# Loading and splitting the shared expert's weights, b13 and x2t inside the attention steps of a cross-attention and mixture-of-experts kernel

## The chip, the core and the metric

One core of one Trainium2 chip runs the whole program in one launch. The metric is device microseconds of that launch, the median over several runs.

## What is computed

Two layers over x (4 batches of 1024 tokens, 256 wide, fp32):

```
x = x + xattn(layernorm(x), ctx, ctx, mask, Wq..Wo, bq..bo)   # 16 heads of 16, 77 keys a batch
x = x + ffn(layernorm(x))
  scores = softmax(xt @ gate_w.T); top 2 of 8 experts, weight w
  y += (silu(w*x @ w1[e].T + b1[e]) @ w2[e].T + b2[e]) * (w*x @ w3[e].T + b3[e])   for the 2 experts
  z  = (silu(xt @ sw1.T) * (xt @ sw2.T)) @ sw3.T                                   # shared expert, 512 wide
  x + y + z
```

A product of two fp32 matrices is made of three passes: each operand is split into a high part (rounded to the matmul's type) and a low part (the rest), and high*high, high*low and low*high are added up.

## The kernel before

The 4096 tokens are 8 groups (NG = 8) of 512, two groups a batch. The program is unrolled and has three stages.

**Attention steps**, s = -1 to 7. Step s runs the attention of group s (scores, softmax, probabilities times values, four tiles of 128 tokens), the rest of group s-1 (output projection, layernorm, x2T, gate, routing) and the front of group s+1 (layernorm, query projection). Every engine has a function `step` and runs its own part of it in program order. The keys are expanded per batch into `kbd`, the values into `vblk`, both made during the setup.

**Shared expert, groups 0 to 3**, with what is left of group 7 between its first products. PE runs `shared_up(g, i)` (x2t times sw1 and sw2, 12 matmuls of 512 columns), `shared_down(g, i)` (times sw3), ACT runs `silu`, DVE `gated` and `gated_low`. PE opens this stage with `raw_lo.wait(pe, 1)`, `shared_up(0, 0)`, `attn_T(7, 7)`, `shared_up(0, 1)`, `out_proj(7)`, and `raw_lo.wait(pe, 2)` stands ahead of `shared_down(0, 0)`. `shared_up(g, 0)` waits for the landing of x2t(g).

**Experts**, 71 tiles of 128 gathered rows, then the shared expert of groups 4 to 7 and the final sums.

Weights of the FFN come in as 11 raw pieces k: sw1, sw2, sw3 (k = 0, 1, 2), then experts 0 to 7 (k = 3 to 10). `load_raw(k)` (L456) puts piece k in one half of the double buffer `w_raw`, after piece k-2 has been split. `raw_high(k)` on ACT (L765) writes the high part to `sw_sb` or `we_sb`, `raw_low(k)` on DVE (L1107) the low part. Pieces 3 to 10 are split at places of the shared expert's stage that `split_at` gives; neither these nor their loads 5 to 10 are touched by the change.

x2t: each step stores x2T of group s-1 to DRAM (L431); the shared expert reads it back with `load_x2t` (L460). All these transfers are on SP's one queue, in the order of the program. Before, SP waits at the end of its steps for `s_done` of group 7 (all score products of the last group), because the destinations lie over the memory of the attention stage, in which `kbd` was laid out first. Then it loads pieces 0 and 1, waits until the store of x2t of group 6 has landed (`x2t_out.wait(sp, NG - 2)`), loads x2t(0), piece 2, x1(0), x2t(1), piece 3, b13 (L485, 2 MB, the expert biases on all partitions), piece 4.

ACT splits pieces 0 and 1 behind its last step, loads the Silu table, and splits piece 2 between `silu(0, 0)` and `silu(0, 1)`. DVE splits 0 and 1 in its last step between `route_pos` and the last `norm`, and piece 2 between `low(7, attnT)` and `gated(0, 1)`.

Other names of the prediction: `probs_V` (L1437), `attn_T` and `xn2_T` (transposes, L1353), `x1_stats` (L1040 adds the residual, then layernorm statistics), `scale_shift` on POOL (L592 to L597, the layernorm's scale and shift), `normalise` on ACT (L714), `norm` on DVE (L1026, L1030), `probT_tile` on ACT (L707), `scatter` on POOL (L624).

Of the kernel before, what the change touches and what calls it, by code (L numbers as in the profile page):

```python
# [6 lines left out]
F32R = mybir.dt.float32r  # L7
# [82 lines left out]
def xattn_ffn_kernel(nc, x, ctxT, mask, mask_rows, wq, wk, wv, wo, bq, bk, bv, bo, gate, w13, w2, b13, b2,  # L90
# [7 lines left out]
    with ExitStack() as ctx:  # L98
# [16 lines left out]
        def sb1(name, shape, dt=F32):  # L115
            return sb(name, shape, dt, ph1)

        kbd = sb1("kbd", [P, B, 2, DC, HH * SK], F32R)  # L120
# [4 lines left out]
        wk_sb = sb1("wk_sb", [P, DC, D])  # L125
        wv_sb = sb1("wv_sb", [P, DC, D])
        ctx_sb = sb1("ctx_sb", [P, DC, B, SK])
        wq_sb = sb1("wq_sb", [P, 2, DC, D], F32R)
        bq_sb = sb1("bq_sb", [P, DC])
        bk_sb = sb1("bk_sb", [P, DC])  # L130
        bv_sb = sb1("bv_sb", [P, D])
        mask_i = sb1("mask_i", [P, B, SK], I32)
# [14 lines left out]
        kT = sb1("kT", [P, DC, B, SK])  # L147
        khi = sb1("khi", [P, DC, B, SK], F32R)
        klo = sb1("klo", [P, DC, B, SK], F32R)
        vblk = sb1("vblk", [P, B, NCH, VN])  # L150
        vb = sb1("vb", [SK, B, D])
        vaug = sb1("vaug", [SK, B, H, VW])
        xa = sb1("xa", [P, TT, D])
        xn = sb1("xn", [P, TT, D])
        st1 = sb1("st1", [P, TT, 6])
# [69 lines left out]
        def sb2(name, shape, dt=F32):  # L225
            return sb(name, shape, dt, ph2)

        with ExitStack() as raw:
            w_raw = sb("w_raw", [P, 2, WE], F32, raw)
        b2_sb = sb2("b2_sb", [P, E, D])  # L230
        ph2.enter_context(nc.sbuf_tensor("raw_rest", [P, 2 * WE - E * D], F32))
        b13_sb = sb2("b13_sb", [P, E, 2 * HID])
        sw_sb = sb2("sw_sb", [P, 2, 3, DC * I2], F32R)
        x2t_sb = sb2("x2t_sb", [P, 2, 2, DC, GT], F32R)
        x1_sb = sb2("x1_sb", [P, TT, D])
        zx = sb2("zx", [P, TT, D])

# [106 lines left out]
        def steps(body):  # L344

            body(-1, False, False, True)
            body(0, False, True, True)
            body(1, True, True, True)  # L350

        def split_at(g, i):

# [52 lines left out]
        def _(sp):  # L406
            def load_x(g):
                sp.dma_start(xa[:, :, :], x_g[g]).then_inc(x_in.sem, 16)

            def load_xr(g):  # L410
                sp.dma_start(xr[:, :, :], x_g[g]).then_inc(xr_in.sem, 16)

            sp.dma_start(wk_sb[:, :, :], wk).then_inc(s_wk, 16)
            sp.dma_start(ctx_sb[:, :, :, :], ctxT).then_inc(s_wk, 16)
            load_x(0)
            sp.dma_start(cst[:, :], consts).then_inc(s_cst, 16)
            sp.dma_start(wq_raw[:, :, :], wq).then_inc(s_wqo, 16)
            sp.dma_start(wv_sb[:, :, :], wv).then_inc(s_wv, 16)
            sp.dma_start(wo_raw[:, :, :], wo).then_inc(s_wqo, 16)
            sp.dma_start(gate_raw[:, :, :], gate).then_inc(s_wqo, 16)  # L420
            load_xr(0)

            def step(s, ffn, att, front):
                if ffn:
                    x1_ok.wait(sp, s - 1)
                    sp.dma_start(x1_g[s - 1], x1[:, :, :]).then_inc(x1_out.sem, 16)
                if ffn and att:
                    load_xr(s)
                if ffn:
                    x2T_lo.wait(sp, s - 1)  # L430
                    sp.dma_start(x2t_d[s - 1], f32(x2T[:, :, :, :]).rearrange("p h c t -> p (h c t)")  # L431
                                 ).then_inc(x2t_out.sem, 16)
                if front and not (isinstance(s, int) and s + 2 >= NG):
                    xn_ok.wait(sp, s + 1)
                    load_x(s + 2)


            steps(step)
            for s in range(2, NG - 2):
                step(s, True, True, True)  # L440
            step(NG - 2, True, True, True)
            step(NG - 1, True, True, False)


            def load_raw(k):
                j = k % 2
                raw_lo.wait(sp, k - 2)
                if k < NW:
                    w, n = (sw1, sw2, sw3)[k].rearrange("p c n -> p (c n)"), DC * I2
                    parts = ((w_raw[:, j, 0:n // 2], w[:, 0:n // 2]), (w_raw[:, j, n // 2:n], w[:, n // 2:n]))  # L450
                else:
                    e = k - NW
                    parts = ((w_raw[:, j, 0:W13], w13[e].rearrange("p c n -> p (c n)")),
                             (w_raw[:, j, W13:WE], w2[e].rearrange("p c n -> p (c n)")))
                for to, w in parts:
                    sp.dma_start(to, w).then_inc(raw_in[j].sem, 16)  # L456

            def load_x2t(g):
                x2t_in.wait(sp, g - 1)
                sp.dma_start(f32(x2t_sb[:, bass.ds(g % 2, 1)]).rearrange("p a h c t -> p (a h c t)"),  # L460
                             x2t_d[bass.ds(g, 1)].rearrange("a p n -> p (a n)")).then_inc(x2t_in.sem, 16)

            def load_x1(g):
                sp.dma_start(x1_sb[:, :, :], x1_g[bass.ds(g, 1)].rearrange("a p t d -> p (a t) d")).then_inc(x1_in.sem, 16)

# [3 lines left out]
            def load_xs(t, j):  # L469
# [1 line left out]
                sp.dma_start(xs[:, j, :], xs_d[bass.ds(row, P), :]).then_inc(xs_in[j].sem, 16)  # L471

            s_done.wait(sp, NG - 1)
            load_raw(0)
            load_raw(1)
            x2t_out.wait(sp, NG - 2)
            load_x2t(0)
            load_raw(2)
            x1_out.wait(sp, NG - 2)
            load_x1(0)  # L480
            x1_ok.wait(sp, NG - 1)
            sp.dma_start(x1_g[NG - 1], x1[:, :, :]).then_inc(x1_out.sem, 16)
            load_x2t(1)
            load_raw(3)
            sp.dma_start(b13_sb[:, :, :], b13.partition_broadcast(P)).then_inc(s_b13, 16)  # L485
            x2T_lo.wait(sp, NG - 1)
            sp.dma_start(x2t_d[NG - 1], f32(x2T[:, :, :, :]).rearrange("p h c t -> p (h c t)")
                         ).then_inc(x2t_out.sem, 16)
            load_raw(4)
            for g in range(NB):  # L490
                if g == NB - 1:
                    rows_ready(sp)
# [79 lines left out]
        def _(pool):  # L572
# [73 lines left out]
                        kbd_blocks(b)  # L646

            steps(step)
            for s in range(2, NG - 1):
                step(s, True, True, True)  # L650
            step(NG - 1, True, True, False)
            scale_shift(NG - 1, mv2, ve2, ng2, rs2, nm2, ln2_mv, ln2_ve, ln2_rs, ln2_nm, xn2_ok)
            scatter(NG - 2)
            scatter(NG - 1)
# [34 lines left out]
        def _(act):  # L689
# [77 lines left out]
            def step(s, ffn, att, front):  # L767
# [3 lines left out]
                if att:  # L771
                    exp_tile(s, 0)
                    if behind:
                        scale_rows(s - 2, (0,))
                    probT_tile(s, 0, (0,))
                    if behind:
                        scale_rows(s - 2, (1,))
                    probT_tile(s, 0, (1, 2))
                    exp_tile(s, 1)
                    if behind:  # L780
                        scale_rows(s - 2, (2,))
                    probT_tile(s, 1, (0,))
# [19 lines left out]
                    probT_tile(s, 2, (0, 1))  # L802
                if ffn:
                    gate_out(s - 1)
                if att:
                    probT_tile(s, 2, (2,))
                if front:
# [14 lines left out]
                        nc.scalar.activation(qT[:, HI, c, :], GB[c][:, :], ACT.Identity,  # L822
                                             bias=bq_sb[:, c:c + 1]).then_inc(q_hi.sem, 1)
            steps(step)
            for s in range(2, NG - 1):
                step(s, True, True, True)
            step(NG - 1, True, True, False)


            def silu(g, i, split=None):  # L830
# [9 lines left out]
                if split is not None:  # L840
                    raw_high(split)

            raw_high(0)
            raw_high(1)
            nc.scalar.preload_act_table(ACT.Silu)
            pv_done.wait(act, NG - 1)
            silu(0, 0)
            high(NG - 1, attnT, GB, aT_done, aT_hi)
            raw_high(2)
            silu(0, 1)  # L850
            scale_rows(NG - 2, (0, 1, 2, 3))
            x2T_done.wait(act, NG - 2)
# [45 lines left out]
        def _(dve):  # L898
# [214 lines left out]
            def step(s, ffn, att, front):  # L1113
# [8 lines left out]
                if ffn:  # L1122
                    x1_stats(s - 1)
                elif att:
                    value_blocks(1, GB)
                if att:
                    norm(s, 0)
                    softmax(s, 2)
# [24 lines left out]
                    norm(s, 2)  # L1153
                if ffn:
                    route_weights(s - 1)
                    route_pos(s - 1, RKB)
                if att and not front:
                    raw_low(0)
                    raw_low(1)
                if front:  # L1160
                    for c in range(DC):
                        q_hi.wait(dve, s + 1, c)
# [14 lines left out]
            nc.vector.tensor_copy(tri_b[:, :], cst[:, C_TRI:C_TRI + P]).then_inc(s_dve0, 1)  # L1177
            chain[0] += 1
            steps(step)
            for s in range(2, NG - 1):  # L1180
                step(s, True, True, True)
            step(NG - 1, True, True, False)


            def table_parts():
# [47 lines left out]
            gated(0, 0)  # L1233
            gated_low(0, 0)
            low(NG - 1, attnT, GB, aT_hi, aT_lo)
            raw_low(2)
            gated(0, 1)
            gated_low(0, 1)
            x1_stats(NG - 1)
# [109 lines left out]
        def _(pe):  # L1349
# [209 lines left out]
            pe.wait_ge(s_pool0, 7)  # L1559
            pe.wait_ge(s_dve0, 1)  # L1560
            steps(step)
            for s in range(2, NG - 1):
                step(s, True, True, True)
            step(NG - 1, True, True, False)


            def shared_up(g, i):
# [179 lines left out]
```

## Time and profile before

| what | value |
|---|---|
| median of 3 runs | 668.56 us (668.32 to 668.81) |
| profiled execution, its own time | 665.46 us |
| its span, first to last instruction | 663.3 us |
| PE matmul busy | 607.2 us (92%) |
| PE weight load busy | 537.8 us (81%) |
| DVE / ACT / POOL busy | 488.9 (74%) / 309.6 (47%) / 225.2 us (34%) |
| moved by DMA | 93.74 MB, mean 141 GB/s |

The span begins at 0 us; the last product of the attention steps ends near 302 us and the experts begin near 398 us. Time stamps are us from the span's start.

### The profile page before, as it was taken

Reading aid. Unit: us, or ns where it says so; the run is one execution under the profiler, and the core shown is the slowest. Engines: PE = TensorE matmul, PEld = TensorE weight load, DVE = VectorE, ACT = ScalarE, POOL = GpSimd, SP = SyncE. Lnnn points to the kernel's source line nnn. Section 1 sums busy time; section 2 is a strip of 40 time slices with the busy share of each in tenths; the row PEclk is TensorE's granted clock in tenths of the full one; section 3 lists DMA queues with packets and bytes.
Section 4 is the critical chain, followed back from the end, with each engine's and each line's share of the span. In section 5 each row is a group of like instructions: output and inputs, shape, how many; then the busy total and the mean of one; then the engine's idle time right before and its main releaser. Section 6 shows DMA issues by size and latency. Waiting matters only on the chain.

```text
span 663.3 us, 13550 instructions
## 1 busy us (share of the span) xinstructions
PE 607.2 (92%) x4000; PEld 537.8 (81%) x4000; DVE 488.9 (74%) x1180; ACT 309.6 (47%) x631; POOL 225.2 (34%) x337
## 2 busy tenths in 40 slices
PE   5799999999999999996889989999999999999994
PEld 3599888888889888895778777888888888878884
DVE  4975878787777878773557667788888788856665
ACT  2244556657575748474664343334344333422221
POOL 3019020716152525361328302444444444430000
PEclk9798999999999899997989989999999999999999
DMA  7101222423232313156696775333333333338984
GB/s 258 32 2 32 65 96 64 148 77 141 84 129 85 131 55 124 56 161 221 225 351 214 277 258 201 100 98 105 105 100 96 98 112 98 97 125 283 318 285 147
DMA packets 58793, 93.74 MB, mean 141 GB/s; under 512 B 5768, under 2 KB 48008, under 8 KB 56424
## 3 DMA queue, kind: packets, MB, share of 16 engines
q1 hardware_dynamic: 50784, 72.55, 33.5%
q0 software_dynamic: 7136, 19.96, 8.3%
q8 instruction: 33, 0.54, 0.4%
q10 hardware_dynamic: 808, 0.42, 0.3%
q14 instruction: 32, 0.26, 0.1%
HBM read 54.09 MB, written 38.83 MB: 140 GB/s over the span
## 4 chain that ended last, share of the span: by engine, by line
PE 48%; DVE 16%; DMA 14%; ACT 9%; issue 8%; POOL 3%; SPq 1%; DVEq 0%; POOLq 0%; ACTq 0%
PE ps L1360 33%; PE ps L1437 6%; DMA ys_scratch<-ye,yidx 6%; DMA xs<-xs_scratch 4%; PE ps L1426 3%; DVE prob L1009 3%; DMA w_raw<-in_w 2%; ACT xn L714 2%; DVE st L909 2%; DVE mx L1002 2%; PE ps L1634 1%; PE ps L1353 1%; PE ps L1386 1%; DVE attnT L925 1%; DVE gf L1216 1%
## 5 line engine op out<-in xcount | busy, mean ns | idle before, releaser
L1360 PE MATMUL ps<-we_sb,xsT 128*128 x426 | 110.4, 394 | 0.0
L680 POOL DMA_INDIRECT ys_scratch<-ye,yidx x71 | 69.6, 980 | 110.0 <-DMA ys_scratch<-ye,yidx 81.5
L1360 PE MATMUL ps<-x2t_sb,sw_sb 128*128 (+1 forms) x384 | 96.8, 403 | 4.8 <-DMA x2t_sb<-x2t_scratch 4.8
L1360 PEld LDWEIGHTS ps<-x2t_sb,sw_sb 128*128 128x128 f32 x384 | 72.7, 196 | 19.1 <-issue 5.0
L1360 PEld LDWEIGHTS ps<-we_sb,xsT 128*128 128x128 f32 x426 | 75.2, 188 | 12.4
L1437 PE MATMUL ps<-vblk,probT 128*128 128x102 f32 x640 | 79.6, 280 | 0.0
L1437 PEld LDWEIGHTS ps<-vblk,probT 128*128 128x128 f32 x640 | 77.6, 197 | 1.4
L872 ACT ACTIVATE hT<-ps 128x256 fp32r<-128x256 f32 x71 | 27.3, 384 | 106.1 <-PE ps L1657 106.1
L707 ACT ACTIVATE probT<-ps 128x512 f32<-128x512 f32 (+1 forms) x96 | 47.3, 520 | 62.0 <-PE ps L1426 61.8
L624 POOL DMA_INDIRECT xs_scratch<-scaled,posi x64 | 66.5, 1039 | 23.7 <-issue 16.8
L1360 PE MATMUL ps<-kbd,qT 128*128 128x308 f32 (+2 forms) x384 | 68.4, 324 | 1.4 <-DVE prob L1009 0.9
L1360 PE MATMUL ps<-we_sb,hT 128*128 x426 | 68.4, 296 | 0.3 <-DVE hT L1287 0.3
L1281 DVE TENSOR_TENSOR hb<-ps,b_sb 128x512 f32<-128x512 f32 x71 | 49.1, 692 | 25.3 <-PE ps L1360 25.3
L592 POOL TENSOR_SCALAR ve<-mv 128x4 f32<-128x4 f32 x16 | 3.6, 227 | 182.8 <-DVE mv L914 182.7
L1360 PEld LDWEIGHTS ps<-sw_sb,gs 128*128 128x128 f32 x384 | 51.1, 197 | 14.5 <-DVE gs L1221 7.9
L1360 PE MATMUL ps<-sw_sb,gs 128*128 128x256 f32 x384 | 53.8, 291 | 9.9 <-DVE gs L1221 9.8
L1360 PEld LDWEIGHTS ps<-kbd,qT 128*128 128x128 f32 x384 | 55.9, 190 | 8.3 <-DVE prob L1009 6.5
L1360 PEld LDWEIGHTS ps<-we_sb,hT 128*128 128x128 f32 x426 | 55.3, 189 | 0.5 <-issue 0.5
L1002 DVE TENSOR_REDUCE mx<-ps 128x6 f32<-128x462 f32 (+1 forms) x96 | 53.3, 575 | 1.3 <-PE ps L1360 0.3
L1009 DVE TENSOR_TENSOR prob<-ps,mx 128x462 f32<-128x462 f32 (+1 forms) x96 | 52.5, 573 | 0.0
L1426 PE MATMUL ps<-cst,prob 128*128 128x128 f32 x320 | 46.9, 277 | 3.8 <-ACT probT L707 2.0
L1216 DVE TENSOR_TENSOR gf<-ga,ps 128x512 f32<-128x512 f32 x32 | 21.9, 683 | 35.0 <-ACT ga L833 35.0
(154 smaller groups left out, 1032.5 us busy)
## 6 DMA issues: line engine op xcount, KB each, us to landing
xs<-xs_scratch SPq DMA_DIRECT2D x71, 130.0 KB, 2.1
x2t_scratch<-x2T SPq DMA_DIRECT2D x8, 1024.0 KB
x2t_sb<-x2t_scratch SPq DMA_DIRECT2D x8, 1024.0 KB
xa<-in_x SPq DMA_DIRECT2D x8, 512.0 KB, 4.0
xr<-in_x SPq DMA_DIRECT2D x8, 512.0 KB, 4.8
x_scratch<-x SPq DMA_DIRECT2D x8, 512.0 KB, 3.2
x_sb<-x_scratch SPq DMA_DIRECT2D x8, 512.0 KB, 5.6
w_raw<-in_w SPq DMA_DIRECT2D x8, 512.0 KB, 4.4
```

The costliest lines, as they stand in the source:

```text
L624: pool.indirect_dma_start(xs_d, bass.IndirectOffsetOnAxis(posi[:, i:i + 1], 0), scaled[:, g % 2, i, :], None,).then_inc(scat.sem, 16)
L680: pool.indirect_dma_start(ys_d, bass.IndirectOffsetOnAxis(yidx[:, j:j + 1], 0), ye[:, j, :], None).then_inc(y_out[j].sem, 16)
L707: nc.scalar.activation(probT[:, 4 * j:4 * j + n, :], PTB[(3 * t + j) % 2][:, 0:n * P].rearrange("p (c t) -> p c t", t=P), ACT.Copy).then_i ...
L714: last = nc.scalar.activation(dst[:, t, :], src[:, t, :], ACT.Identity, bias=nm[:, t:t + 1], scale=rs[:, t:t + 1])
L872: nc.scalar.activation(hT[:, (j + 1) % 2, HI], ps[4 + (j + 1) % 2][:, 0:HID].rearrange("p (c t) -> p c t", t=P), ACT.Copy).then_inc(hT_hi. ...
L1002: nc.vector.reduce_max(mx[:, h0:h1], SB[j][:, 0:(h1 - h0) * SK].rearrange("p (h k) -> p h k", k=SK), axis=AX).then_inc(mx_done.sem, 1)
L1009: nc.vector.tensor_tensor(pr[:, h0:h1, :], SB[j][:, 0:(h1 - h0) * SK].rearrange("p (h k) -> p h k", k=SK), mx[:, h0:h1].unsqueeze(2).broad ...
L1216: nc.vector.tensor_tensor(gf[:, i % 2, :], ga[:, i % 2, :], ps[2 * (i % 2) + 1][:, :], ALU.mult).then_inc(gf_ok.sem, 1)
L1281: nc.vector.tensor_tensor(hb[:, j, :], ps[2 + j % 2][:, :], b13_sb[:, e, :].rearrange("p a n -> p (a n)"), ALU.add).then_inc(hb_ok.sem, 1)
L1360: ins = nc.tensor.matmul(o, lhsT(a), rhs(b), start=first and n == 0, stop=last and n == len(PASSES) - 1, **kw)
L1426: last = nc.tensor.transpose(PTB[(3 * t + j) % 2][:, (ch % 4) * P:(ch % 4 + 1) * P], prob[:, t % 2, ch * P:(ch + 1) * P], ident)
L1437: last = nc.tensor.matmul(PVB[:, c0:c0 + VN], probT[:, ch, :], vblk[:, b, ch, :].rearrange("p a n -> p (a n)"), start=(ch == 0), stop=(ch ...
```

## The change

Memory: the tensors that are used in the setup alone are laid out first, then `kbd`, `wq_sb`, `bq_sb`, `vblk`; in the second stage `sw_sb`, `x2t_sb`, `b13_sb` come first and then `w_raw`. So `sw_sb` and `x2t_sb` lie over setup tensors, `b13_sb` over the keys of batches 0 and 1, `w_raw` over those of batches 1 and 2.

SP: b13, x2t(0) and x2t(1) are loaded in step 4, pieces 0 and 1 in step 5, piece 2 in step 6, pieces 3 and 4 in step 7. Splits: piece 0 early in step 6, piece 1 late in step 6, piece 2 early in step 7. The loops over the steps are written as one.

```diff
+EARLY_SPLIT = {6: 0, 7: 2}
+LATE_SPLIT = {6: 1}
+KBD_UP = 96
...
-        kbd = sb1("kbd", [P, B, 2, DC, HH * SK], F32R)
...
         vaug = sb1("vaug", [SK, B, H, VW])
+        sb1("kbd_up", [P, KBD_UP])
+        kbd = sb1("kbd", [P, B, 2, DC, HH * SK], F32R)
+        wq_sb = sb1("wq_sb", [P, 2, DC, D], F32R)
+        bq_sb = sb1("bq_sb", [P, DC])
+        vblk = sb1("vblk", [P, B, NCH, VN])
...
+        sw_sb = sb2("sw_sb", [P, 2, 3, DC * I2], F32R)
+        x2t_sb = sb2("x2t_sb", [P, 2, 2, DC, GT], F32R)
+        b13_sb = sb2("b13_sb", [P, E, 2 * HID])
         with ExitStack() as raw:
             w_raw = sb("w_raw", [P, 2, WE], F32, raw)
...
             def step(s, ffn, att, front):                    # SP
                 if ffn:
                     x1_ok.wait(sp, s - 1)
                     sp.dma_start(x1_g[s - 1], x1[:, :, :]).then_inc(x1_out.sem, 16)
                 if ffn and att:
                     load_xr(s)
+                if s == NG - 1:
+                    load_raw(3)
                 if ffn:
                     x2T_lo.wait(sp, s - 1)
                     sp.dma_start(x2t_d[s - 1], ...
+                if s + 2 < NG:
                     xn_ok.wait(sp, s + 1)
                     load_x(s + 2)
+                if s == 4:
+                    s_done.wait(sp, 3)
+                    sp.dma_start(b13_sb[:, :, :], b13.partition_broadcast(P)).then_inc(s_b13, 16)
+                    x2t_out.wait(sp, 1)
+                    load_x2t(0)
+                    load_x2t(1)
+                if s == 5:
+                    s_done.wait(sp, 5)
+                    load_raw(0)
+                    load_raw(1)
+                if s == 6:
+                    load_raw(2)
+                if s == 7:
+                    load_raw(4)
...
             s_done.wait(sp, NG - 1)
-            load_raw(0)
-            load_raw(1)
-            x2t_out.wait(sp, NG - 2)
-            load_x2t(0)
-            load_raw(2)
             x1_out.wait(sp, NG - 2)
             load_x1(0)
             x1_ok.wait(sp, NG - 1)
             sp.dma_start(x1_g[NG - 1], x1[:, :, :]).then_inc(x1_out.sem, 16)
-            load_x2t(1)
-            load_raw(3)
-            sp.dma_start(b13_sb[:, :, :], b13.partition_broadcast(P)).then_inc(s_b13, 16)
             x2T_lo.wait(sp, NG - 1)
             sp.dma_start(x2t_d[NG - 1], ...
-            load_raw(4)
...
                     if behind:                               # ACT, step
                         scale_rows(s - 2, (0,))
+                    if s in EARLY_SPLIT:
+                        raw_high(EARLY_SPLIT[s])
                     probT_tile(s, 0, (0,))
...
                     gate_out(s - 1)
+                if s in LATE_SPLIT:
+                    raw_high(LATE_SPLIT[s])
                 if att:
                     probT_tile(s, 2, (2,))
...
-            raw_high(0)                                      # ACT, behind the steps
-            raw_high(1)
             nc.scalar.preload_act_table(ACT.Silu)
             pv_done.wait(act, NG - 1)
             silu(0, 0)
             high(NG - 1, attnT, GB, aT_done, aT_hi)
-            raw_high(2)
...
                     x1_stats(s - 1)                          # DVE, step
...
+                if s in EARLY_SPLIT:
+                    raw_low(EARLY_SPLIT[s])
                 if att:
                     norm(s, 0)
...
                     route_weights(s - 1)
+                if s in LATE_SPLIT:
+                    raw_low(LATE_SPLIT[s])
+                if ffn:
                     route_pos(s - 1, RKB)
-                if att and not front:
-                    raw_low(0)
-                    raw_low(1)
...
             low(NG - 1, attnT, GB, aT_hi, aT_lo)             # DVE, behind the steps
-            raw_low(2)
             gated(0, 1)
```

## Rows read from the trace of the kernel before

**Rows 1.** Windows: us, busy (instructions) by engine, PEclk, DMA share, GB/s
```profile
307.00:312.40 5.40, 5.40 (x13) 4.13 (x14) 0.00 (x0) 0.00 (x0) 0.00 (x0) 0.50 0.31 107
```

**Rows 2.** The chain that ended last: start us, us, what
```profile
293.18 4.93 DMA x2t_scratch<-x2T
298.13 8.71 DMA x2t_sb<-x2t_scratch
```

**Rows 3.** Timeline, 299 to 328: start, us, engine, line, count [idle before <-releaser]
```profile
299.78 2.38 PE L1437 MATMUL ps<-vblk,probT 128*128 128x102 f32 x20
...
305.16 0.42 DVE L1030 TENSOR_TENSOR attn<-ps,rsum 128x256 f32<-128x256 f32 x1
...
306.98 5.46 PE L1360 MATMUL ps<-x2t_sb,sw_sb 128*128 128x512 f32 x12 [4.82 <-DMA x2t_sb<-x2t_scratch]
...
312.23 1.24 PE L1353 MATMUL ps<-cst,attn 128*128 128x128 f32 x8
...
313.22 3.03 PE L1360 MATMUL ps<-x2t_sb,sw_sb 128*128 128x512 f32 x12
...
316.50 2.99 PE L1360 MATMUL ps<-wo_sb,attnT 128*128 128x256 f32 x24 [0.24 <-DVE attnT L925]
...
319.60 1.28 DVE L1040 TENSOR_TENSOR x<-xr,ps 128x512 f32<-128x512 f32 x2
...
326.90 1.09 PE L1353 MATMUL ps<-cst,xn 128*128 128x128 f32 x8 [1.80 <-ACT xn L714]
```

**Rows 4.** Timeline, the same 12 matmuls later in the shared expert
```profile
338.34 2.98 PE L1360 MATMUL ps<-x2t_sb,sw_sb 128*128 128x512 f32 x12
```

**Rows 5.** Tile w_raw, whole span: count, duration ns min/median/max, first and last start
```profile
L765 ACT ACTIVATE sw_sb<-w_raw x3: 1057/1057/1061, 301.0 to 315.4; 128x1024 fp32r<-128x1024 f32 x3
L1107 DVE TENSOR_TENSOR sw_sb<-w_raw,sw_sb x3: 1224/1226/1226, 302.2 to 316.5; 128x1024 fp32r<-128x1024 f32 x3
...
DMA to landing us min/median/max: 3.3/5.6/11.7
```

**Rows 6.** Timeline of step 6, ACT and DVE where splits are inserted
```profile
246.52 0.60 ACT L707 ACTIVATE probT<-ps 128x512 f32<-128x512 f32 x1 [2.67 <-PE ps L1426]
...
251.22 0.26 DVE L1026 RECIPROCAL rsum<-ps 128x16 f32<-128x16 f32 x1 [2.17 <-PE ps L1437]
...
263.23 0.38 ACT L707 ACTIVATE probT<-ps 128x256 f32<-128x256 f32 x1 [1.46 <-PE ps L1426]
...
269.17 0.19 DVE L1086 TENSOR_TENSOR posA<-ps,base 128x32 f32<-128x32 f32 x1 [2.50 <-ACT probT L707]
```

**Rows 7.** Timeline of SP's queue in steps 4 and 5
```profile
190.60 0.37 SPq L408 DMA_DIRECT2D xa<-in_x  x1
211.52 0.38 SPq L426 DMA_DIRECT2D x_scratch<-x  x1
...
225.18 0.37 SPq L408 DMA_DIRECT2D xa<-in_x  x1
```

**Rows 8.** Tile b_sb (b13 and b2): the two loads' landing times
```profile
DMA to landing us min/median/max: 4.8/8.7/12.6
```

**Rows 9.** Windows behind two later stalls of PE, columns as Rows 1
```profile
344.00:347.00 3.00, 3.00 (x14) 2.96 (x15) 2.85 (x6) 0.57 (x2) 0.34 (x2) 0.54 0.88 293
...
383.40:388.00 4.60, 4.53 (x19) 4.00 (x20) 2.98 (x3) 2.01 (x2) 0.00 (x0) 0.63 0.89 299
```

**Rows 10.** Timeline: POOL undisturbed; POOL and ACT in step 6; POOL beside a split
```profile
199.99 0.96 POOL L624 DMA_INDIRECT xs_scratch<-scaled,posi  x1 [0.30 <-issue]
...
250.70 0.20 POOL L597 TENSOR_TENSOR nm<-ng,rs 128x4 f32<-128x4 f32 x1
...
253.69 2.07 ACT L714 ACTIVATE xn<-x,nm,rs 128x256 f32<-128x256 f32 x4
...
358.62 1.76 DVE L1107 TENSOR_TENSOR we_sb<-w_raw,we_sb 128x1536 fp32r<-128x1536 f32 x1 [0.68 <-ACT we_sb L765]
359.07 2.14 POOL L624 DMA_INDIRECT xs_scratch<-scaled,posi  x1 [0.30 <-issue]
```

More of the change, by code:

```diff
@@ L127, in xattn_ffn_kernel @@
         ctx_sb = sb1("ctx_sb", [P, DC, B, SK])
-        wq_sb = sb1("wq_sb", [P, 2, DC, D], F32R)
-        bq_sb = sb1("bq_sb", [P, DC])
         bk_sb = sb1("bk_sb", [P, DC])
@@ L149, in xattn_ffn_kernel @@
         klo = sb1("klo", [P, DC, B, SK], F32R)
-        vblk = sb1("vblk", [P, B, NCH, VN])
         vb = sb1("vb", [SK, B, D])
         vaug = sb1("vaug", [SK, B, H, VW])
+        sb1("kbd_up", [P, KBD_UP])
[3 more added lines that the diff above has]
+        vblk = sb1("vblk", [P, B, NCH, VN])
         xa = sb1("xa", [P, TT, D])
@@ L231, in xattn_ffn_kernel @@
         ph2.enter_context(nc.sbuf_tensor("raw_rest", [P, 2 * WE - E * D], F32))
-        b13_sb = sb2("b13_sb", [P, E, 2 * HID])
-        sw_sb = sb2("sw_sb", [P, 2, 3, DC * I2], F32R)
-        x2t_sb = sb2("x2t_sb", [P, 2, 2, DC, GT], F32R)
         x1_sb = sb2("x1_sb", [P, TT, D])
@@ L344, in steps @@
         def steps(body):
-            body(-1, False, False, True)
-            body(0, False, True, True)
-            body(1, True, True, True)
+            for s in range(-1, NG):
+                body(s, s > 0, s >= 0, s + 1 < NG)
         def split_at(g, i):
@@ L411, in load_xr @@
                 sp.dma_start(xr[:, :, :], x_g[g]).then_inc(xr_in.sem, 16)
[L413 to L442, printed above, removed]
             def load_raw(k):
@@ L461, in load_x2t, with step @@
                              x2t_d[bass.ds(g, 1)].rearrange("a p n -> p (a n)")).then_inc(x2t_in.sem, 16)
+            sp.dma_start(wk_sb[:, :, :], wk).then_inc(s_wk, 16)
+            sp.dma_start(ctx_sb[:, :, :, :], ctxT).then_inc(s_wk, 16)
+            load_x(0)
+            sp.dma_start(cst[:, :], consts).then_inc(s_cst, 16)
+            sp.dma_start(wq_raw[:, :, :], wq).then_inc(s_wqo, 16)
+            sp.dma_start(wv_sb[:, :, :], wv).then_inc(s_wv, 16)
+            sp.dma_start(wo_raw[:, :, :], wo).then_inc(s_wqo, 16)
+            sp.dma_start(gate_raw[:, :, :], gate).then_inc(s_wqo, 16)
+            load_xr(0)
+            def step(s, ffn, att, front):
+                if ffn:
+                    x1_ok.wait(sp, s - 1)
+                    sp.dma_start(x1_g[s - 1], x1[:, :, :]).then_inc(x1_out.sem, 16)
+                if ffn and att:
+                    load_xr(s)
+                if s == NG - 1:
+                    load_raw(3)
+                if ffn:
+                    x2T_lo.wait(sp, s - 1)
+                    sp.dma_start(x2t_d[s - 1], f32(x2T[:, :, :, :]).rearrange("p h c t -> p (h c t)")
+                                 ).then_inc(x2t_out.sem, 16)
+                if s + 2 < NG:
+                    xn_ok.wait(sp, s + 1)
+                    load_x(s + 2)
+                if s == 4:
[12 more added lines that the diff above has]
+                    load_raw(4)
+            steps(step)
             def load_x1(g):
@@ L648, in _ @@
             steps(step)
-            for s in range(2, NG - 1):
-                step(s, True, True, True)
-            step(NG - 1, True, True, False)
             scale_shift(NG - 1, mv2, ve2, ng2, rs2, nm2, ln2_mv, ln2_ve, ln2_rs, ln2_nm, xn2_ok)
@@ L824, in _ @@
             steps(step)
-            for s in range(2, NG - 1):
-                step(s, True, True, True)
-            step(NG - 1, True, True, False)
             def silu(g, i, split=None):
@@ L1155, in step @@
                     route_weights(s - 1)
+                if s in LATE_SPLIT:
+                    raw_low(LATE_SPLIT[s])
+                if ffn:
                     route_pos(s - 1, RKB)
-                if att and not front:
-                    raw_low(0)
-                    raw_low(1)
                 if front:
@@ L1179, in _ @@
             steps(step)
-            for s in range(2, NG - 1):
-                step(s, True, True, True)
-            step(NG - 1, True, True, False)
             def table_parts():
@@ L1561, in _ @@
             steps(step)
-            for s in range(2, NG - 1):
-                step(s, True, True, True)
-            step(NG - 1, True, True, False)
             def shared_up(g, i):
```

## Prediction

> **What bounds the kernel now.** I read the busy shares first: PE is busy 92% of the span, so a gain has to come from time in which PE stands or runs slowly. The forty slices of the page show where: the granted clock falls in the slice that begins at 298 us, the border between the attention steps and the shared expert. The chain of waits there runs outside the engines: the store of x2t of group 6, then the read of x2t(0), which lands at 298.13 + 8.71 = 306.84 us [rows 2]. On the timeline PE ends the last `probs_V` at 299.78 + 2.38 = 302.16, and its next product starts at 306.98, 4.82 us later, released by that landing [rows 3]. The windows show the second half of the price: after this stall PE runs at a granted clock of 0.50, that is at 1.2 instead of 2.4 GHz, up to 312.4 [rows 1]. So the 12 matmuls of `shared_up(0, 0)` take 5.46 us [rows 3], where the same 12 take 2.98 later [rows 4]. The reader is to see one late transfer that costs twice: PE waits, and then PE is slow.
>
> The read of x2t(0) is not late for want of data: group 0 was stored in step 1. It is late because SP waits for the last scores (its destination lies on live keys) and then for the store of group 6. The split of pieces 0 and 1 is nearly as late: DVE's last `norm`, at 305.16, stands behind it [rows 3, 5]. Both must go for the stall to go.
>
> **The change part by part.**
>
> *Read of x2t(0) and splits of sw1 and sw2 moved ahead of the border.* In step 4 to 6 all three are long done when PE leaves the steps. From 302.16, PE then does `shared_up(0, 0)` in 2.98 us [rows 4], and `attn_T` up to the start of the next product in 313.22 - 312.23 = 0.99 us [rows 3]: 3.97 us. Before, from 302.16 to 313.22, it was 11.06 us. The difference is **7.09 us**: 4.82 of waiting and 2.27 of slow clock. What is late next? `attn_T` needs the last `norm`. Before, its last instruction ends at 305.16 + 0.42 = 305.58 [rows 3]; without the splits ahead of it DVE does it as soon as `probs_V` ends at 302.16, so it ends near 303, ahead of 305.1 when `shared_up(0, 0)` ends. No new wait stands there. The Silu table load on ACT falls under the same matmuls.
>
> *Split of sw3 (piece 2) moved from the border to step 7.* Before, `raw_low(2)`, 1.22 us, begins at 316.5 on DVE [rows 5], ahead of `gated(0, 1)`, and so `x1_stats` starts at 319.60 [rows 3]. Its second half could not begin before `out_proj` ends at 316.50 + 2.99 = 319.49 and takes half of 1.28 us, so it could end at 320.13 instead of 320.88: at most 0.75 us. `gated(0, 1)` still waits for ACT's `ga`, which follows the product that ends at 313.22 + 3.03 = 316.25, and that leaves DVE about 0.5 us earlier. PE waits 1.80 us for what follows from `x1_stats` before `xn2_T` [rows 3], so this goes through. I take **0.5 us**, bounds 0 and 0.75.
>
> *Splits inserted in steps 6 and 7.* Three times 1.06 us on ACT and 1.23 on DVE [rows 5]. Each stands ahead of an instruction that waits anyway for PE or ACT [rows 6]. Early, step 6: ACT idles 2.67 us ahead of `probT_tile(6, 0)`, DVE 2.17 ahead of `norm(6, 0)`. Late, step 6: ACT idles 1.46 ahead of the last `probT` of tile 2, DVE 2.50 ahead of `route_pos`. Step 7 repeats the early pair within 0.01 us. The smallest cover is 1.46 - 1.06 = 0.40 us. Cost 0; with every cover gone 3 x (1.06 + 1.23) = 6.9 us. I take 0, since the waits of these rows are for PE, which gets no new work.
>
> *Waits added to SP and what is queued behind.* `s_done` of steps 3 and 5 is past when SP reaches it. The one that stands is that of x2t(1) for x2t(0) in step 4. SP issues x(6) at 190.60, and its next step begins with the store of x1 at 211.52, 20.92 us later [rows 7]. Between them come 2 MB of b13 and 1 MB of x2t. Even with the worst landings that the trace has for the two, 12.6 [rows 8] and 8.71 us [rows 2], both in crowded stretches, one behind the other, SP is free at 21.3, that is 0.4 us late. Behind it are that store and the load of xr(5), which nobody needs before the next step. Price 0. The loads of x for the front stand ahead of the added ones in steps 4 and 5. Piece 0 is issued behind 225.18 [rows 7] and ACT gets to its split at 246.52 - 2.67 = 243.85 [rows 6], 18 us later, where the slowest landing of a piece is 11.7 us [rows 5].
>
> *Transfers taken from the border* (b13, two x2t, five pieces, some 7 MB) free the queue there, but I find nothing in 307 to 345 that waits for a transfer, so this counts nothing.
>
> One rule of the Trainium skill speaks against the place of the early splits. In the trace POOL's scatter instruction takes 0.96 us when undisturbed and 2.14 when it starts 0.45 us behind a DVE split of 1.76 [rows 10]: it seems to stand until the split is over. The page "SBUF — State Buffer", section "Who interferes with whom", says why: a DVE instruction with two inputs in SBUF shuts out a GpSimd instruction that reads SBUF. `raw_low(0)` and `raw_low(2)` would begin just when POOL starts `scale_shift` of layernorm 2. By the row alone: `nm` ends at 250.90, ACT's `normalise` takes it at 253.69 [rows 10], so 2.79 us of cover stand against a delay of at most 1.23. By the rule, too, the sum stays, and only its rival below gets its chance.
>
> **Sum.** 7.09 + 0.5 = 7.6 us. The profiled execution's 665.46 us (span 663.3 and 2.2 around it) becomes 657.9. The runs' median is 668.56, 3.1 us above that execution; taking the same gain from it gives **661.0 us**. What lies behind the border (the rest of the shared expert, the experts) hangs on this chain and moves ahead as a whole.
>
> The later stalls keep their length, but not surely their slow clock: behind them 344 to 347 ran at 0.54, which loses 3 x 0.46 = 1.4 us, and 383.4 to 388 at 0.63, which loses 1.7 [rows 9]. Either can vanish or come again elsewhere when all moves by 7.6 us: 661.0 - 3.1 = 657.9 to 661.0 + 3.1 = 664.1.
>
> **The rivals.**
>
> *The clock isn't given back.* The wait goes, but PE enters the shared expert slowly all the same, as some shorter pause ahead of it keeps the clock low. For it: the clock dips behind two later stalls of PE as well [rows 9]. Against: from 299.78 to 302.16 PE runs without a pause and would go on. Gain 4.82 + 0.5 = 5.3: 663.2 us.
>
> *The splits hold the steps up.* POOL's layernorm chain loses 1.23 us in each of steps 6 and 7, by the rule above, and the cover of 2.79 us is used up by something else in the same place: 2 x 1.23 = 2.5 us given back, 663.5 us. Against: the cover is over twice the delay [rows 10].
>
> *It doesn't do what it says.* Something else holds PE at 302, for instance a piece that is split no earlier because an engine reaches its place late: 668.6 us. Against: every split has over 30 us between its place and the border, except piece 2, which nobody needs before `out_proj` is over.
>
> *Slower: ACT stands in `raw_high(0)`.* ACT is in order; if piece 0 isn't there at 243.85, exp, probT and so PE stand behind it. The price is one for one from 18.2 us of landing time plus the cover of 2.67 - 1.06 = 1.6, that is from 19.8 us after the issue; the gain is eaten at 27.4. A landing of 30 us would give 668.56 - 7.6 + 10.2 = 671.2. For it: SP's queue has 3 MB more in it one step earlier. Against: those have 30 us to drain, and 11.7 is the worst seen.
>
> **How the numbers follow.** The forecast gets 0.66, the clock 0.14, the splits 0.07, no effect 0.06, slower 0.07. The range takes in the two dips and, with them, the first two rivals: 657.9 to 664.2, which leaves out the 0.13 of the last two and a little of each end. The measurement can tell about 0.2%, 1.3 us: faster 0.66 + 0.14 + 0.07 = 0.87, same 0.06, slower 0.07.
>
> **What would show it.** Right: in the profile after, PE goes from `probs_V` into `shared_up(0, 0)` near 302 with under 0.3 us of idle time, its 12 matmuls take about 3.0 us at a granted clock of 1.00, and `out_proj` of group 7 starts about 7 us earlier; ACT's and DVE's waits ahead of the four rows of Rows 6 shrink by 1.06 and 1.23 us, and the products of steps 6 and 7 keep their times. Wrong: a wait for w_raw or x2t in steps 5 to 7, a step longer than the one before, a new wait of PE between 302 and 327, or an equal stall at a later place that takes the time back.

## The result and the profile after

| what | before | after |
|---|---|---|
| median, 4 runs each | 668.44 us | 658.10 us (656.35 to 659.03) |
| ratio, 95% interval | | 0.9845 [0.9819, 0.9872] |
| profiled execution, its span | 665.46, 663.3 us | 656.35, 654.1 us |

The forecast was 661.0 us in a range of 657.9 to 664.2: 7.6 us faster, where this first comparison shows 10.3. Both kernels were run again beside each other. Over all their executions in this study the mean is 667.0 us before (67 executions) and 658.7 after (16): **8.3 +- 1.4 us**.

The timeline of the changed kernel at the border, in the columns of Rows 3, answers to those rows:

```profile
298.40 2.38 PE L1436 MATMUL ps<-vblk,probT 128*128 128x102 f32 x20
...
300.55 3.01 PE L1359 MATMUL ps<-x2t_sb,sw_sb 128*128 128x512 f32 x12
...
301.16 0.42 DVE L1031 TENSOR_TENSOR attn<-ps,rsum 128x256 f32<-128x256 f32 x1
...
303.40 1.03 PE L1352 MATMUL ps<-cst,attn 128*128 128x128 f32 x8
...
304.19 2.99 PE L1359 MATMUL ps<-x2t_sb,sw_sb 128*128 128x512 f32 x12
...
307.62 3.02 PE L1359 MATMUL ps<-wo_sb,attnT 128*128 128x256 f32 x24 [0.44 <-DVE attnT L926]
...
317.40 1.09 PE L1352 MATMUL ps<-cst,xn 128*128 128x128 f32 x8 [1.16 <-ACT xn L717]
```

PE goes from the last `probs_V` into `shared_up(0, 0)` with no wait at all; the 12 matmuls take 3.01 us where [rows 3] had 5.46; the last `norm`, 301.58 at its end, is done long before `attn_T`. From the end of `probs_V`, 300.78, to the next product are 3.41 us instead of 11.06.

The windows of the changed kernel, columns as in Rows 1: the border, then the two later stalls of PE and what follows each.

```profile
300.70:303.40 2.70, 2.70 (x13) 2.14 (x13) 0.68 (x2) 0.00 (x0) 0.00 (x0) 1.00 0.69 257
...
332.00:334.40 2.40, 0.01 (x1) 0.01 (x1) 2.34 (x4) 1.82 (x2) 0.00 (x0) 1.00 0.00 0
334.40:337.50 3.10, 3.10 (x14) 3.00 (x15) 2.85 (x6) 0.67 (x2) 0.34 (x2) 0.55 0.61 191
...
371.00:374.00 3.00, 0.49 (x4) 0.50 (x5) 2.97 (x5) 1.11 (x2) 0.00 (x0) 1.00 0.61 210
374.00:378.50 4.50, 4.50 (x30) 4.01 (x29) 2.45 (x2) 2.53 (x3) 0.00 (x0) 1.00 0.90 315
```

At the border the granted clock is now 1.00 [rows 1 had 0.50 there]. Behind the stall at 332 it falls to 0.55, as before; behind that at 371 it doesn't, where [rows 9] have 0.63.

Where the splits went, the timeline of ACT, DVE and POOL in step 6 of the changed kernel, columns as in Rows 6:

```profile
242.28 1.04 ACT L768 ACTIVATE sw_sb<-w_raw 128x1024 fp32r<-128x1024 f32 x1
245.12 0.60 ACT L710 ACTIVATE probT<-ps 128x512 f32<-128x512 f32 x1 [1.80 <-PE ps L1425]
...
247.48 1.19 DVE L1108 TENSOR_TENSOR sw_sb<-w_raw,sw_sb 128x1024 fp32r<-128x1024 f32 x1
247.75 1.00 POOL L598 TENSOR_SCALAR ve<-mv 128x4 f32<-128x4 f32 x1 [11.40 <-DVE mv L915]
...
249.82 0.26 DVE L1027 RECIPROCAL rsum<-ps 128x16 f32<-128x16 f32 x1 [1.15 <-PE ps L1436]
250.00 0.20 POOL L603 TENSOR_TENSOR nm<-ng,rs 128x4 f32<-128x4 f32 x1
...
252.29 2.07 ACT L717 ACTIVATE xn<-x,nm,rs 128x256 f32<-128x256 f32 x4
...
261.84 0.38 ACT L710 ACTIVATE probT<-ps 128x256 f32<-128x256 f32 x1 [0.52 <-PE ps L1425]
...
267.78 0.19 DVE L1087 TENSOR_TENSOR posA<-ps,base 128x32 f32<-128x32 f32 x1 [1.37 <-ACT probT L710]
```

All four waits that cover the splits in [rows 6] are still there, smaller by 0.87 to 1.13 us, somewhat less than a split: 1.80, 1.15, 0.52 and 1.37 us are left of 2.67, 2.17, 1.46 and 2.50. `out_proj` of steps 6 and 7 starts 34.57 us apart, where it was 34.48 before.

### The profile page after: what moved, and what is told of

It reads as the page before. It is cut to its first block, busy times and chain, and to the rows that moved or that the text cites. A ratio compares the mean times of both kernels' runs of the same rounds, so it can differ in the third digit from the quotient of the medians.

```text
span 654.1 us, 13550 instructions
## 1 busy us (share of the span) xinstructions
PE 599.6 (92%) x4000; PEld 532.1 (81%) x4000; DVE 488.5 (75%) x1180; ACT 309.5 (47%) x631; POOL 227.3 (35%) x337
## 4 chain that ended last, share of the span: by engine, by line
PE 50%; DVE 17%; DMA 11%; ACT 9%; issue 8%; POOL 3%; SPq 1%; DVEq 0%; POOLq 0%; ACTq 0%
PE ps L1359 35%; PE ps L1436 7%; DMA xs<-xs_scratch 4%; DMA ys_scratch<-ye,yidx 4%; PE ps L1425 4%; DVE prob L1010 3%; ACT xn L717 2%; DMA w_raw<-in_w 2%; DVE st L910 2%; DVE attnT L926 2%; DVE mx L1003 2%; PE ps L1630 2%; PE ps L1352 1%; ACT we_sb L768 1%; ACT probT L710 1%
## 5 line engine op out<-in xcount | busy, mean ns | idle before, releaser
L1359 PE MATMUL ps<-x2t_sb,sw_sb 128*128 (+1 forms) x384 | 93.8, 394 | 0.0
L1359 PEld LDWEIGHTS ps<-x2t_sb,sw_sb 128*128 128x128 f32 x384 | 70.6, 190 | 13.4
L598 POOL TENSOR_SCALAR ve<-mv 128x4 f32<-128x4 f32 x16 | 5.2, 327 | 172.2 <-DVE mv L915 172.1
L702 ACT ACTIVATE prob<-prob 128x1232 f32<-128x1232 f32 x32 | 39.4, 1231 | 12.6 <-DVE prob L1010 12.6
```

The lines of the kernel that those rows point to most:

```text
L702: nc.scalar.activation(prob[:, t % 2, 0:HK], prob[:, t % 2, 0:HK], ACT.Exp).then_inc(exp_done.sem, 1)
L1359: ins = nc.tensor.matmul(o, lhsT(a), rhs(b), start=first and n == 0, stop=last and n == len(PASSES) - 1, **kw)
```

## The experiments

To compare traces I cut each span at places of PE: the end of the last `probs_V`; the start of `shared_up(0, 1)` (the stretch between is the border); the first expert; `shared_up` of group 4; the end. This table is worked out from the timelines; its numbers are us, and its first column is the time at which the steps end.

| kernel | steps end | border | to first expert | experts | tail | span |
|---|---|---|---|---|---|---|
| before, first trace | 302.16 | 11.06 | 85.02 | 188.89 | 76.17 | 663.3 |
| before, again | 301.98 | 11.00 | 82.75 | 190.68 | 76.19 | 662.6 |
| after, first trace | 300.78 | 3.41 | 82.52 | 191.24 | 76.15 | 654.1 |
| after, again | 301.06 | 3.42 | 82.79 | 188.24 | 76.19 | 651.7 |
| after, third | 300.90 | 3.42 | 85.12 | 192.24 | 76.22 | 657.9 |
| e1, loads alone | 300.85 | 5.46 | 84.62 | 192.85 | 76.92 | 660.7 |
| e2, x2t read late | 302.28 | 8.64 | 84.12 | 192.93 | 76.43 | 664.4 |
| e3, sw3 split at the border | 300.73 | 3.42 | 84.66 | 190.31 | 76.58 | 655.7 |
| e4, b13 at the border | 302.32 | 3.42 | 85.51 | 191.03 | 76.92 | 659.2 |
| e5, splits doubled | 302.53 | 3.42 | 83.72 | 189.84 | 77.19 | 656.7 |
| e6, piece 0 late | 310.66 | 3.41 | 82.41 | 191.55 | 76.17 | 664.2 |
| e7, x2t(3) behind piece 8 | 302.00 | 3.41 | 86.56 | 191.12 | 76.21 | 659.3 |
| e8, piece 8 ahead of x1 and xz | 300.68 | 3.41 | 80.12 | 188.66 | 77.03 | 649.9 |

**Both kernels again: is the rest of the 10.3 us a second gain?** No edit.

> The kernel before, unchanged, to see how far its executions differ among themselves. Theory A (the change gives 7.6 us at the border, and the rest of the measured 10.3 us is the slow clock that comes and goes elsewhere): its times spread over 2 to 4 us, a longer one goes with a lower granted clock, and the profile shows the 4.8 us wait of PE at the border and a granted clock near 0.5 behind it. Theory B (the change also frees the transfers behind the border and gains 2 to 3 us there in every execution): the times lie within 1 us at one granted clock, so the missing 2.7 us can't come from this kernel's spread.

> The changed kernel, unchanged, beside it. Theory A: 7.6 to 10.3 us faster in the median, a spread of 2 to 3 us that follows the granted clock; with an execution of each kernel at an equal number of clock dips the difference is 7.6 to 8. Theory B: 10 us faster at equal dips, and from the border's end to the first expert the changed kernel is over 1.5 us shorter in every trace.

> The changed kernel once more, for more executions: with 7.6 us taken off at the border and 0.45 us at x1_stats its mean lies 8 us under that of the kernel before; 10 us or more would speak for a second gain behind the border.

Measured: the kernel before 667.49 us (664.45 to 671.01), the changed kernel 660.48 (654.43 to 662.41) and, the second time, 659.98 (654.66 to 661.11), with ratios of 0.989 [0.9843, 0.9937] and 0.9887 [0.9838, 0.9936] to the kernel before. One kernel's executions spread by a standard deviation of 2.2 us (before) and 2.5 (after), so a median of four is no sharper than a microsecond or two. The border is the same in every trace of a kernel, 11.06 and 11.00 against 3.41, 3.42 and 3.42. The stretch to the first expert is 82.75 to 85.02 us before and 82.52 to 85.12 after: it differs more within a kernel than between the two. Theory B falls; nothing else that these traces show behind the border gains the rest, so I take what is beyond 8 us in the first comparison for spread. A longer execution goes with a lower granted clock only in part: the correlation over the executions is -0.4 before and -0.7 after.

**e1: the loads without the splits.**

```diff
-EARLY_SPLIT = {6: 0, 7: 2}
-LATE_SPLIT = {6: 1}
+EARLY_SPLIT = {}
+LATE_SPLIT = {}
...
+            raw_high(0)                      # ACT, behind its steps
+            raw_high(1)
...
+                if att and not front:        # DVE, behind route_pos
+                    raw_low(0)
+                    raw_low(1)
...
             s_done.wait(sp, NG - 1)
+            load_raw(2)                      # and 3, 4 behind the stores of x1 and x2t
```

Piece 2 is split between the first shared products, as before.

> Only the loads of b13, x2t(0), x2t(1) and of pieces 0 and 1 are early; the splits of pieces 0, 1 and 2 and the loads of 2, 3 and 4 stand at the border as before. Theory A (two things were late at the border: the read of x2t by 4.8 us and the splits by about 2): ACT splits right behind its last probT, DVE's second split ends about 1.9 us after PE has left the steps, PE waits 1.5 to 2.2 us, x1_stats is 0.5 us later: 2 to 3 us slower than the changed kernel, about 660.5. Rival (the read of x2t alone was the cause): PE doesn't wait, 0 to 0.5 us slower.

Measured: 662.63 us; over its 10 executions 3.0 +- 2.0 us slower than the changed kernel. The timeline of PE shows the wait, and whom it is for:

```profile
302.71 2.97 PE L1363 MATMUL ps<-x2t_sb,sw_sb 128*128 128x512 f32 x12 [1.87 <-DVE sw_sb L1108]
...
320.15 1.09 PE L1356 MATMUL ps<-cst,xn 128*128 128x128 f32 x8 [1.78 <-ACT xn L714]
```

1.87 us at the border with no slow clock behind it, and 0.63 us between `shared_up(0, 1)` and `xn2_T` (13.84 against 13.21). The read of x2t alone was not enough: with it early, the splits are late by 1.9 us.

**e2: the splits without the read.**

```diff
-                    x2t_out.wait(sp, 1)
-                    load_x2t(0)
-                    load_x2t(1)
...
             s_done.wait(sp, NG - 1)
+            x2t_out.wait(sp, NG - 2)
+            load_x2t(0)
             x1_out.wait(sp, NG - 2)
             load_x1(0)
             x1_ok.wait(sp, NG - 1)
             sp.dma_start(x1_g[NG - 1], ...
+            load_x2t(1)
```

> The changed kernel with x2t(0) and x2t(1) read at the border as before, behind the store of group 6; everything else early. Theory A: the store goes out near 292 us, lands 4.9 later, the read lands 5.3 to 8.7 us after that, at 302 to 305.4; PE waits 1.2 to 4.6 us and runs slowly behind it for up to 2.3 more: 1.2 to 6.9 us slower than the changed kernel, most likely 4, near 662. Rival (the splits alone were the cause): no wait, 0 us.

Measured: 664.40 us; over its 10 executions 5.8 +- 2.1 us slower than the changed kernel.

```profile
305.74 4.55 PE L1359 MATMUL ps<-x2t_sb,sw_sb 128*128 128x512 f32 x12 [3.46 <-DMA x2t_sb<-x2t_scratch]
...
310.92 2.99 PE L1359 MATMUL ps<-x2t_sb,sw_sb 128*128 128x512 f32 x12
```

PE waits 3.46 us for the landing and the 12 matmuls then take 4.55 instead of 3.01 us: 5.2 us more at the border in all, 8.64 against 3.42. So the read costs the border more than the splits do. The two single costs, 5.2 and 2.0 us, come near the 7.65 that both cost together, but not because the waits stand one behind the other: they run side by side (3.46 and 1.87 us alone, 4.82 together). With the read alone late, it landed 7.3 us after its issue, where before it took 8.71, and the slow matmuls behind the shorter wait lost 1.5 us instead of 2.4.

**e3: the split of sw3.** EARLY_SPLIT without 7: 2, `raw_high(2)` and `raw_low(2)` back at the border, piece 4 loaded behind them.

> The changed kernel with the split of sw3 (piece 2) back between the first shared products, and the load of piece 4 behind it. Theory A (that split holds DVE ahead of gated(0, 1) and so x1_stats): from the start of shared_up(0, 1) to xn2_T 13.65 us, as in the kernel before, instead of 13.21; the border stays at 3.4 us; 0.45 us in all. Rival (x1_stats waits for PE alone): 13.2 us, no difference.

Measured, one execution: 657.85 us. `shared_up(0, 1)` starts at 304.15 and `xn2_T` here:

```profile
318.00 1.09 PE L1353 MATMUL ps<-cst,xn 128*128 128x128 f32 x8 [1.80 <-ACT xn L716]
```

13.85 us, against 13.20 or 13.21 in the three traces of the changed kernel and 13.68 and 13.62 before. The term is there: 0.64 us by this pair, 0.41 to 0.47 by before and after. It also gets through: from `shared_up(0, 1)` to the product behind the stall near 371 it takes 69.89 us in e3 and 69.23 to 69.58 in the changed kernel.

**e4: b13 at the border.** The load of b13 taken out of step 4 and put behind the store of x1 of group 7.

> The changed kernel with the 2 MB of b13 loaded behind the store of x1 of group 7, as before; all else early. Theory A (a transfer at the border that nobody waits for costs nothing there): PE's pieces from the end of the steps to the first expert as in the two traces of the changed kernel, border 3.4 us, from there to the first expert 82.5 to 82.8 us, within 0.3. Theory B (b13 crowds the queue and holds up what follows): x2t(2), x1 and the pieces land later, that stretch is 84 us or more.

Measured, one execution: 661.36 us, and the stretch to the first expert is 85.5 us, which would be Theory B's number. But its cause isn't the transfer. The timeline of PE:

```profile
319.03 1.09 PE L1352 MATMUL ps<-cst,xn 128*128 128x128 f32 x8 [1.16 <-ACT xn L717]
...
375.35 2.92 PE L1359 MATMUL ps<-sw_sb,gs 128*128 128x256 f32 x12 [3.19 <-DVE gs L1221]
378.07 4.40 PE L1359 MATMUL ps<-x2t_sb,sw_sb 128*128 x12
```

From the end of the steps to `xn2_T` it takes 16.71 us (after: 16.62 in the first trace), to the product at 375.35 it takes 73.03 (after: 72.73). Behind it the same 24 matmuls take 7.1 us where the first trace of the changed kernel has 4.4: a slow clock behind a stall that both have, which the third trace of the changed kernel, with b13 early, shows as well (85.12). I read this as Theory A, within 0.3 us; my expectation named a stretch that the clock can lengthen by itself.

**e5: the splits doubled.** Each of the three splits is done twice in its place, the second behind the first by a semaphore.

> Each of the three splits of the shared expert's weights is done twice in its place in steps 6 and 7 (3 more instructions of 1.05 us on ACT, 3 of 1.2 on DVE). Theory A (they lie in covers that the trace shows): after the first split ACT has 1.6 us left early and 0.5 late, DVE 1.15 early and 1.4 late, so the doubled ones show for 0.5 to 1.0 us in all, at the late place of step 6 above all; the steps end 0.5 to 1.0 us later than in the changed kernel. Rival (ACT and DVE set the pace of the steps): 3 x 2.25, some 6.8 us later.

Measured, one execution: 660.17 us. ACT, then DVE, at the late place of step 6:

```profile
260.88 1.05 ACT L770 ACTIVATE sw_sb<-w_raw 128x1024 fp32r<-128x1024 f32 x1
261.96 1.06 ACT L772 ACTIVATE sw_sb<-w_raw 128x1024 fp32r<-128x1024 f32 x1
262.93 0.37 ACT L711 ACTIVATE probT<-ps 128x256 f32<-128x256 f32 x1
```
```profile
268.68 1.23 DVE L1115 TENSOR_TENSOR sw_sb<-w_raw,sw_sb 128x1024 fp32r<-128x1024 f32 x1
269.82 0.18 DVE L1091 TENSOR_TENSOR posA<-ps,base 128x32 f32<-128x32 f32 x1
```

Both covers are gone now: no wait stands ahead of `probT` or `posA`. `out_proj` of steps 6 and 7 starts at 242.14 and 277.80, 35.66 us apart, 1.1 more than in the changed kernel. But most of that isn't the second split. The granted clock falls to 0.50 inside this step, and in e4, which has the single splits, it does so at the same place. The same window of e5, then of e4, columns as in Rows 1:

```profile
263.10:264.60 1.50, 1.50 (x9) 1.50 (x9) 0.90 (x3) 1.50 (x4) 1.20 (x2) 0.50 0.47 181
```
```profile
263.10:264.60 1.50, 1.50 (x9) 1.50 (x9) 1.06 (x2) 1.50 (x3) 1.20 (x2) 0.50 0.52 195
```

In e4 the two `out_proj` are 35.55 us apart, so the second splits show for 0.11 us there. From the second `out_proj` to the end of the steps it is 24.73 us in e5 and 24.67 in e4. That is 0.2 us in all, one execution against one, under the expected 0.5 to 1.0 and far under the rival's 6.8. The single splits lie under waits, and even a second one in the same place costs little.

**e6: the slower rival made real.** Pieces 0 and 1 are loaded in step 6 behind xr instead of in step 5.

> Pieces 0 and 1 are loaded in step 6 behind xr, not in step 5, so the load of piece 0 goes out near 246 us, when ACT already stands at its split. The rival that ends slower, made real: ACT stands from 242.3 until the landing near 251 to 252, everything behind it on ACT is late one for one above the 1.6 us of cover, PE loses 6 to 8 us in step 6 and perhaps 1 to 2 more of slow clock behind that; the gain at the border is eaten. Other view (ACT's delay is caught up within the step): under 3 us.

Measured, one execution: 666.44 us. ACT, then PE, in step 6:

```profile
253.40 1.06 ACT L767 ACTIVATE sw_sb<-w_raw 128x1024 fp32r<-128x1024 f32 x1 [10.72 <-DMA w_raw<-in_sw]
```
```profile
255.00 0.69 PE L1424 MATMUL ps<-cst,prob 128*128 128x128 f32 x2 [7.40 <-ACT probT L709]
255.48 4.17 PE L1435 MATMUL ps<-vblk,probT 128*128 128x102 f32 x20
```

ACT stands 10.72 us, PE 7.40, and the 20 matmuls behind it take 4.17 instead of 2.38 us. `out_proj` of steps 6 and 7 is 44.1 us apart instead of 34.5 to 34.6: some 9.6 us, more than the whole gain. The mechanism is real; the change stays clear of it because piece 0 goes out a step earlier.

**e7 and e8: the next wait.** In the changed kernel ACT stands 2.3 to 2.6 us for piece 8 (expert 5) and PE 2.9 to 3.2 behind it near 371. SP issues x2t(3), x1(2), the store of xz(1) and then piece 8. e7 puts x2t(3) behind piece 8; e8 leaves x2t(3) and puts piece 8 ahead of the other two:

```diff
             for g in range(NB):
...
+                if g == 2:
+                    load_raw(8)
                 if g:
                     zx_ok.wait(sp, g - 1)
                     load_x1(g)
                     store_xz(g - 1)
```

> The changed kernel with one order turned round in the shared expert: the read of x2t(3) goes out behind piece 8 (expert 5) instead of ahead of it. In the changed kernel ACT stands 2.4 us for that piece and PE 3.0 us near 371. Theory (queue order: 1 MB that is needed 13 us later stands ahead of what is needed first): that wait of PE goes, and the stretch from the border to the first expert is 79.5 to 80.5 us instead of 82.5 to 82.8; 2 to 3 us faster than the changed kernel, near 656. Rival (x2t(3) now comes too late, or the rate of the transfers is what binds): PE waits instead for x2t(3) or for the next piece, 0 us.

> The changed kernel with piece 8 (expert 5) loaded ahead of x1(2) and of the store of xz(1), 1 MB in all, x2t(3) still ahead of all three. Theory (what stands ahead of the piece in the queue sets its landing): it lands 2.5 to 3.5 us earlier, ACT's wait of 2.2 to 2.6 us goes, PE's wait near 372 falls from 3.0 to under 1 us and the slow clock behind it with it: the stretch from the border to the first expert 79.5 to 81 us, 2 to 4 us faster than the changed kernel. Rival (the engines share all transfers in flight, the order in the queue doesn't matter): ACT still waits over 1.5 us, or zx now waits for the store, 0 us.

Measured for e7: 660.10 us, 0.9 +- 2.6 slower than the changed kernel over 6 executions. ACT's wait for piece 8 falls to 0.3 us, and PE waits for x2t(3) instead, which goes out only at 357.96:

```profile
370.01 4.57 PE L1362 MATMUL ps<-x2t_sb,sw_sb 128*128 x12 [5.33 <-DMA x2t_sb<-x2t_scratch]
```

Measured for e8: **653.95 us** (652.46 to 655.98), ratio 0.9826 [0.9785, 0.9867] to the kernel before, 4.6 +- 1.6 us faster than the changed kernel. PE at the place of the wait, the third trace of the changed kernel and e8:

```profile
373.55 2.92 PE L1359 MATMUL ps<-sw_sb,gs 128*128 128x256 f32 x12 [2.91 <-DVE gs L1221]
376.27 4.41 PE L1359 MATMUL ps<-x2t_sb,sw_sb 128*128 x12
```
```profile
371.00 1.69 PE L1361 MATMUL ps<-sw_sb,gs 128*128 128x256 f32 x12 [0.47 <-DVE gs L1223]
372.53 2.91 PE L1361 MATMUL ps<-x2t_sb,sw_sb 128*128 x12
```

Piece 8 goes out at the same time, 355.33 us in e8 and 355.45 in the third trace, but the longest landing of a piece from 330 us on falls from 11.0 to 8.2 us. ACT no longer waits for it, PE's wait falls from 2.91 to 0.47 us, and the clock behind it is 1.00. Of the 4.6 us the shorter wait explains 2.4; up to 2.7 more can come from the slow clock behind the longer wait, which the changed kernel has in its third trace and not in the other two. e8 beats both kernels.

## Why the prediction was right, and where not

- **The border.** The read of x2t(0) and the two splits were late, and both had to go: e2 and e1 show 5.2 and 2.0 us when one of them is left. The term was 7.09 us and is 7.65 (11.06 to 3.41). The mechanism was right and the size 0.56 us short, by taking durations as if they followed one another: PE's next product starts 0.23 us ahead of the modelled end of `probs_V`, `attn_T` starts 2.85 us behind that start and not 2.98, and the 0.99 us of `attn_T`, read where the slow stretch ended, are 0.79.
- **The clock.** It came back whole, 1.00 at the border; the rival of a clock that stays low has nothing here.
- **The split of sw3.** Forecast 0.5 us; 0.41 to 0.47 by the traces of both kernels, 0.64 by e3.
- **The splits in the steps.** Forecast 0; the covers hold, as the rests of 0.52 to 1.80 us show, and doubled splits cost 0.2 us (e5). The cover of 0.40 us computed for the late place is 0.52.
- **POOL beside a split.** POOL's `ve` begins 0.27 us behind the split, takes 1.00 us instead of the 0.22 that it takes at 255.47, and ends 0.08 us behind the split. The Trainium skill, "SBUF — State Buffer", section "Who interferes with whom", says that a DVE instruction with two inputs in SBUF contends with a GpSimd instruction that reads SBUF, and the trace agrees. `nm` is there at 250.20, ACT takes it at 252.29: 2.09 us of cover remain and nothing is lost.
- **SP.** x2t(1) goes out at 202.5 and the next store waits till 211.22; my bound had SP free 0.4 us too late, so it was far on the safe side. It wasn't a bound for each part, though: the first x2t landed in 12.2 us, not within 8.71, but it ran beside b13, which landed in 9.2, and not behind it.
- **Transfers taken from the border.** b13, 2 of the 7 MB, counts nothing, within 0.3 us of one execution (e4). The others weren't tried one by one; that nothing behind the border gained speaks for them too.
- **The slower rival** has its price about as told: 10.7 us of ACT's time cost 9.6 us (e6).
- **What failed** is the statement that the measurement can tell 0.2%, 1.3 us. The executions of one kernel differ with a standard deviation of 2.2 to 2.5 us, so the first medians of four each gave 10.3 us where the sum of the terms, by the traces 7.65 + 0.45, is 8.1 and the mean over all executions 8.3 +- 1.4. The first median, 658.10, lies 0.2 us inside the range, so that it held is in part luck. The 3.1 us to either side were meant for two slow stretches behind the border, and those do come and go (82.5 to 85.1 us to the first expert in one and the same kernel); the spread of the steps and of the experts, which is as large, had no place in it.

One thing stays open. The steps end at 302.0 to 302.2 us in both traces of the kernel before and at 300.8 to 301.1 in the three of the changed one. About 1.1 us of this is there at the first `out_proj`: 69.39 and 69.27 us before, 68.15 to 68.25 after. The granted clock goes with it: before, it is 0.51 and 0.52 from 19 to 26 us and 0.57 from 53 to 57 us, after it is 0.76 and 1.00. The new layout doesn't rule this out, as e2 has 0.52 and 0.57 too, starts `out_proj` at 69.41 and ends its steps at 302.28. Whether the change makes these slow stretches rarer isn't shown: both traces before have the one at 53 us, and of the eleven with the new layout only e2. If it does, part of the 8.3 us comes from there; 8.1 by the terms against 8.3 +- 1.4 can't tell. (e4 and e7 end their steps at 302 us with a clock of 1.00 at 53 us; they have two later steps of 35.5 us instead of 34.5, the changed kernel one.)

## What to carry over

The stall at the border was priced twice, by its length and by the slow clock behind it, and both came back when it went; the stall near 371 had a slow clock behind it in some traces only. Look for such a stall where two stages meet, and list everything that is late there, as taking away one of two leaves the other (e1, e2). Work that was moved ahead cost nothing where each piece fitted into a wait that the trace shows ahead of the next instruction of its engine, and where its data had landed before the engine came to it; with the data late it cost more than the gain (e6). The order in a queue counts: letting the piece that is needed first go ahead of one megabyte took 2.4 us off PE's wait, and the executions were 4.6 +- 1.6 us faster (e8); with x2t(3) put behind the piece instead, the wait only moved there (e7).

## What was not expected

The experts' stage, whose code no kernel here changes, takes 188.2 to 192.9 us. Its length goes with PE's waits for the gathered rows: in the 13 traces it is 188.2 to 189.8 us where these waits come to 4.4 to 4.7 us, and 190.3 to 192.9 where they come to 6.9 to 8.7. PE's longest group of waits from 390 to 580 us, by waits (us in total, times, longest), in the second trace of the changed kernel, in its third, and in e2:

```profile
PE ps L1630 <- DMA xs<-xs_scratch: 4.7, 5, 2.3
```
```profile
PE ps L1630 <- DMA xs<-xs_scratch: 7.5, 8, 1.8
```
```profile
PE ps L1630 <- DMA xs<-xs_scratch: 8.7, 10, 1.9
```

The stage is 188.24, 192.24 and 192.93 us long in these. In the third trace some of it is a slow stretch near 407 to 410 us, at a granted clock of 0.50; the first trace, with 7.5 us of these waits too and no such stretch, has 191.24. Why the same gathers wait 4.7 us in one execution and 8.7 in another was not tried. The other part of the spread is the slow clock: the stall near 371 to 375 is 2.9 to 3.2 us in the first and third trace of the changed kernel and in e4, but in the first the 24 matmuls behind it run at full clock (4.4 us) and in the other two they take 7.1.
